# Four layers in one kernel: one adapter stage that hosts two pieces of the gains, conditions behind sums, loads inside other stages

**Trace summary.** The page is one execution under the profiler, slowest core; times in us unless marked ns, Lnnn a source line. Parts: engine busy times, 40 slices in busy tenths (PEclk is TensorE's granted clock), DMA queues, the critical chain, the costliest instruction groups (busy, mean ns, idle before and its releaser), DMA issues. The chain is left out here.

```text
span 1571.2 us, 17417 instructions
## 1 busy us (share of the span) xinstructions
PE 1045.5 (67%) x5542; PEld 665.0 (42%) x5546; DVE 975.2 (62%) x1980; ACT 568.1 (36%) x1337; POOL 350.4 (22%) x288
## 2 busy tenths in 40 slices
PE   0176675398798888987566767026176875599855
PEld 0144343233455455544343554013165554466433
DVE  7659997226888999888546224746844332244366
ACT  5225654102555456556441430111022220145453
POOL 0000000003222322221003750620177772000031
PEclk9968875589999999999778988666598997799988
DMA  9300000300100100000053972025076774200000
GB/s 375 128 2 2 2 2 1 135 0 8 40 2 14 41 1 14 1 0 1 31 205 106 340 252 93 1 74 188 26 234 206 236 230 171 78 3 3 1 0 28
DMA packets 46781, 128.55 MB, mean 82 GB/s; under 512 B 8419, under 2 KB 14267, under 8 KB 44483
## 3 DMA queue, kind: packets, MB, share of 16 engines
q1 hardware_dynamic: 35939, 95.96, 17.5%
q0 software_dynamic: 10752, 31.47, 6.3%
HBM read 94.77 MB, written 32.90 MB: 81 GB/s over the span
## 5 line engine op out<-in xcount | busy, mean ns | idle before, releaser
L1311 POOL DMA_INDIRECT l_moe_got<-routed_rows,l_moe_get x96 | 99.5, 1037 | 247.3 <-DVE l_moe_get L1572 218.7
L1137 POOL TENSOR_TENSOR l_attn_k<-tok 128x512 f32<-128x512 f32 x32 | 51.6, 1612 | 376.8 <-DVE tok L1164 376.8
L1586 DVE CAST l_moe_put<-l_moe_got 64x1 uint32<-64x1 f32 (+1 forms) x128 | 19.3, 151 | 156.2 <-ACT l_moe_half L1480 98.6
L1377 PE MATMUL l_moe_banks<-l_moe_xsT,l_moe_wt 128*88 128x128 f32 (+1 forms) x768 | 110.2, 291 | 0.0
L1320 POOL DMA_INDIRECT routed_out<-l_moe_y,l_moe_put x96 | 96.4, 1004 | 39.0 <-issue 23.8
L1473 ACT ACTIVATE l_moe_xsT<-l_moe_banks 128x256 f32<-128x256 f32 x96 | 36.7, 382 | 175.4 <-PE l_moe_banks L1366 175.2
L1377 PEld LDWEIGHTS l_moe_banks<-l_moe_xsT,l_moe_wt 128*88 128x88 f32 (+1 forms) x768 | 99.7, 183 | 0.5 <-issue 0.4
L1104 ACT ACTIVATE l_attn_probs<-l_attn_banks,l_attn_bias 128x128 f32<-128x128 f32 (+1 forms) x128 | 52.8, 420 | 125.4 <-DVE l_attn_bias L1175 125.2
L1366 PE MATMUL l_moe_banks<-ident,l_moe_got 128*128 128x128 f32 x192 | 44.4, 316 | 68.5 <-DMA l_moe_got<-routed_rows,l_moe_get 65.9
L304 DVE TENSOR_TENSOR_SCAN gains_f<-gains_dec,gains_f 128x256 f32<-128x256 f32 x128 | 89.2, 756 | 0.3
L1164 DVE TENSOR_TENSOR tok<-l_attn_banks,l_attn_sin 64x512 f32<-64x512 f32 x128 | 88.1, 688 | 1.7
(11 more groups left out here) (335 smaller groups left out, 2653.0 us busy)
## 6 DMA issues: line engine op xcount, KB each, us to landing
l_moe_wt<-in_l_w_e SPq DMA_DIRECT2D x64, 304.0 KB, 3.7
l_moe_wt<-in_l_w_e SPq DMA_DIRECT2D x32, 512.0 KB, 5.1
routed_out<-arrivals_zeros SPq DMA_DIRECT2D x28, 512.0 KB, 14.8
l_moe_wt<-routed_out SPq DMA_DIRECT2D x8, 1024.0 KB, 4.9
l_moe_wt<-routed_out SPq DMA_DIRECT2D x8, 768.0 KB, 6.2
l1a_w_q<-in_l_w_q SPq DMA_DIRECT2D x4, 512.0 KB, 5.7
l1a_w_k<-in_l_w_k SPq DMA_DIRECT2D x4, 512.0 KB, 7.0
l1a_w_v<-in_l_w_v SPq DMA_DIRECT2D x4, 512.0 KB, 7.5
```

Of the source, the lines that this page charges most:

```text
L1137: pool.tensor_tensor(qk["qk".index(kind)][:, u % 2, h, :], straight[:, n % 2, :], crossed[:, n % 2, :], ALU.add).then_inc(s_pos, 1)
L1311: pool.indirect_dma_start(got[:, u % RING, :], None, routed.rows, bass.IndirectOffsetOnAxis(ap=get[:, u:u + 1], axis=0)).then_inc(gathered ...
L1377: last = pe.matmul(banks[0:rows_i, 2 + u % 2, n * P:(n + 1) * P], wt[:, u % ring, at:at + rows_i], xsT[:, u % 2, ct, :], start=ct == 0, st ...
```

**Old kernel.**

| | us |
|---|---|
| median of 3 runs (lowest to highest) | 1583.0 (1580.49 to 1585.79) |
| the profiled execution: its own time / its span | 1572.53 / 1571.2 |
| TensorE matmul busy in the span | 1045.5 (67%) |
| VectorE busy | 975.2 (62%) |
| ScalarE busy | 568.1 (36%) |
| GpSimd busy | 350.4 (22%) |
| mean granted TensorE clock | 0.848 of full speed |

**Task.**

```
def condition(r, k, v, w, u, time_emb):                  # eight times, k = v = the side input
    tf = sigmoid(sum(time_emb))
    decay = exp(-exp(w)) * (0.5 + 0.5 * tf)
    ek, ekv = exp(min(k, 30)), exp(min(k, 30)) * v
    nf, df = scans in time of ekv and ek:  a = a * decay + ...
    nb, db = the same scans backward
    euk = exp(min(u + k, 30))
    gain = (nf + nb - ekv + euk * v) / max(df + db - ek + euk, 1e-8)
    return sigmoid(r) * gain * (0.8 + 0.2 * tf)

def adapter_ffn(x, A, Bw, Wg):                           # layer 0, 8 experts of rank 64
    prob = softmax(x @ Wg.T);  gate = argmax(prob)
    h = einsum('nd,erd->ner', x, A) * one_hot(gate)
    return einsum('ner,eor->no', h, Bw) * 4 * prob[gate]

x = x + attention_16_small_heads(condition(x, ...))      # layer 0
x = x + adapter_ffn(condition(x, ...))
x = x + attention_16_wide_heads(condition(x, ...))       # layer 1
x = x + routed_experts(condition(x, ...))
x = x + attention_over_the_batch(condition(x, ...))      # layer 2
x = x + routed_experts(condition(x, ...))
x = x + attention_16_small_heads(condition(x, ...))      # layer 3
x = x + swiglu_ternary(condition(x, ...))
```

**Modification.**

- The gates, the inner product and the product down become one stage, `adapters`. Its inner product comes ahead of the gates and is kept by ScalarE; the gates are spread over four groups of 32 partitions and multiplied onto it. Between its own steps it runs two pieces of the gains in eight shares, so the wide attention hosts six.
- Both attentions spread the hosted steps over their leading steps as well, not from the first slot alone.
- `Condition` applies the next condition behind the sum of the stage before, quarter by quarter (layer 0's second, layer 1's first, layer 2's second, layer 3's second). The conditions that stay stages of their own are four.
- Weights are issued inside other stages, and awaited there; the blocks that only started or awaited them are gone. The loads of layer 3's weights stand behind the ring of expert weights in layer 2's routed experts. The output is stored in quarters inside the last product.

```diff
+    def share(self, n, slots):
+        return range(n * self.steps() // slots, (n + 1) * self.steps() // slots)
...
+    def issue(self, sp):
+        for (tile, source), loaded in zip(self.pairs, self.loaded):
+            sp.dma_start(tile, source).then_inc(loaded, 16)
...
+            sp.wait_ge(loaded, 16)
...
-                    if beside is not None and step >= 0:
-                        for n in range(step * beside.steps() // SLOTS, (step + 1) * beside.steps() // SLOTS):
+                    if beside is not None:
+                        for n in beside.share(step - steps.start, len(steps)):
                             beside.scalar(act, n)
...
+QUARTERS = [(o, h) for h in range(NT // HALF) for o in range(CT)]
+class Condition:
...
+    def __init__(self, st, m, i, tok, fetched):
+        self.m, self.i, self.tok, self.fetched = m, i, tok, fetched
...
+        self.sig = st.sb("sig", [P, CT, NT])
+        self.tp = st.ps("tp", [P, TT, C]) if tok else None
+        self.s_sig, self.s_h, self.s_rows = (st.sem(n) for n in ("condition_sig", "condition_h", "condition_rows"))
+    def scalar(self, act, s_x):
+        m, per = self.m, TT * HALF // NT
+        def keep(h):
+            act.wait_ge(self.s_rows, h + 1)
+            act.activation(m.tok[:, h * per:(h + 1) * per, :], self.tp[:, h * per:(h + 1) * per, :], ACT.Copy)
+        act.preload_act_table(ACT.Sigmoid)
+        for n, (o, h) in enumerate(QUARTERS):
+            t = slice(h * HALF, (h + 1) * HALF)
+            act.wait_ge(s_x, n + 1)
+            act.activation(self.sig[:, o, t], m.xT[:, o, t], ACT.Sigmoid).then_inc(self.s_sig, 1)
+        if self.tok:
+            for h in range(NT // HALF):
+                keep(h)
+    def vector(self, dve, n):
+        m, (o, h) = self.m, QUARTERS[n]
+        t = slice(h * HALF, (h + 1) * HALF)
+        if n == 0 and self.fetched is not None:
+            dve.wait_ge(self.fetched, 16)
+        dve.wait_ge(self.s_sig, n + 1)
+        dve.tensor_tensor(m.hT[:, o, t], self.sig[:, o, t], m.gain[:, self.i, o, t], ALU.mult).then_inc(self.s_h, 1)
+    def tensor(self, pe):
+        m, per = self.m, TT * HALF // NT
+        for h in range(NT // HALF if self.tok else 0):
+            pe.wait_ge(self.s_h, CT * (h + 1))
+            for j in range(h * per, (h + 1) * per):
+                for ct in range(CT):
+                    last = pe.transpose(self.tp[:, j, ct * P:(ct + 1) * P], m.hT[:, ct, j * P:(j + 1) * P], m.ident[:, :])
+            last.then_inc(self.s_rows, 1)
+def add_product(nc, m, name, w, x, bias=None, mean=None, out=None, condition=None, tok=False, fetched=None):
     kts = w.shape[1]
     with Stage(nc, name) as st:
         acc = st.ps("acc", [P, CT, NT])
-        s_sum, own_dve = st.sem("sum"), st.sem("own_dve")
+        s_sum, own_dve, s_added, s_stored = (st.sem(n) for n in ("sum", "own_dve", "added", "stored"))
         scaled = st.sb("scaled", [P, 2, HALF])
+        behind = None if condition is None else Condition(st, m, condition, tok, fetched)
         with nc.Block() as block:
+            @block.sync
+            def _(sp):
+                if out is not None:
+                    for n, (o, h) in enumerate(QUARTERS):
+                        t = slice(h * HALF, (h + 1) * HALF)
+                        sp.wait_ge(s_added, n + 1)
+                        sp.dma_start(out[:, o, t], m.xT[:, o, t]).then_inc(s_stored, 16)
+                    sp.wait_ge(s_stored, 16 * len(QUARTERS))
             @block.tensor
             def _(pe):
...
+                for o, h in QUARTERS:
+                    t = slice(h * HALF, (h + 1) * HALF)
+                    for k in range(kts):
+                        last = pe.matmul(acc[:, o, t], w[:, k, o * P:(o + 1) * P], x[:, k, t],
+                                         start=k == 0, stop=k == kts - 1)
+                    last.then_inc(s_sum, 1)
+                if behind is not None:
+                    behind.tensor(pe)
+            @block.scalar
+            def _(act):
+                if behind is not None:
+                    behind.scalar(act, s_added)
             @block.vector
             def _(dve):
                 own = Tally(dve, own_dve)
...
+                for n, (o, h) in enumerate(QUARTERS):
+                    t = slice(h * HALF, (h + 1) * HALF)
+                    dve.wait_ge(s_sum, n + 1)
+                    if mean is not None:
+                        own.link(dve.scalar_tensor_tensor(out=scaled[:, n % 2], in0=acc[:, o, t], scalar=mean,
+                                                          in1=m.inv_row[:, t], op0=ALU.mult, op1=ALU.mult))
+                        dve.tensor_tensor(m.xT[:, o, t], m.xT[:, o, t], scaled[:, n % 2], ALU.add).then_inc(s_added, 1)
+                    else:
+                        dve.scalar_tensor_tensor(out=m.xT[:, o, t], in0=acc[:, o, t], scalar=bias[:, o:o + 1],
+                                                 in1=m.xT[:, o, t], op0=ALU.add, op1=ALU.add).then_inc(s_added, 1)
+                    if behind is not None and n:
+                        behind.vector(dve, n - 1)
+                if behind is not None:
+                    behind.vector(dve, len(QUARTERS) - 1)
...
+def adapters(nc, m, name, w, condition, issue, beside):
+    halves = [slice(h * HALF, (h + 1) * HALF) for h in range(2)]
+    pieces = [(h, g) for h in range(2) for g in range(4)]
     with Stage(nc, name) as st:
...
+        spread = st.sb("spread", [P, TT, 4, 32])
...
-        s_moved = [st.sem("moved_by_dve"), st.sem("moved_by_act")]
-        banks = [(g, h) for g in range(4) for h in range(2)]
+        gateT, inner = st.sb("gateT", [P, NT]), st.sb("inner", [P, 4, NT])
+        banks = st.ps("banks", [P, 8, HALF])
+        logits = banks[:, 0, 0:TT * L0_E].rearrange("p (t e) -> p t e", e=L0_E)
+        raw, turned = banks[:, 1:3, :], banks[:, 3:5, :].rearrange("p b t -> p (b t)")
+        wide = [[banks[:, b, :] for b in (5, 6, 7, 0)], [banks[:, b, :] for b in (1, 2, 3, 4)]]
+        down = [banks[:, b, :] for b in (5, 6, 7, 0)]
+        behind = Condition(st, m, condition, False, None)
+        (own_dve, s_cleared, s_logits, s_shift, s_exp, s_gate, s_turned, s_raw, s_moved, s_wide, s_inner, s_sum,
+         s_added) = (st.sem(n) for n in ("own_dve", "cleared", "logits", "shifted", "exp", "gate", "turned", "raw", "raw_moved",
+                                         "wide", "inner", "sum", "added"))
+        s_copied = [st.sem(f"copied{h}") for h in range(2)]
         with nc.Block() as block:
+            @block.gpsimd
+            def _(pool):
+                pool.memset(spread[:, :, :, :], 0.0).then_inc(s_cleared, 1)
+            @block.sync
+            def _(sp):
+                for weights in issue:
+                    weights.issue(sp)
             @block.tensor
             def _(pe):
+                def multiply(n):
+                    h, g = pieces[n]
+                    if n >= 2:
+                        pe.wait_ge(s_moved, n - 1)
+                    for ct in range(CT):
+                        last = pe.matmul(raw[:, n % 2, :], w.w_a[:, ct, g * P:(g + 1) * P], m.hT[:, ct, halves[h]],
+                                         start=ct == 0, stop=ct == CT - 1)
+                    last.then_inc(s_raw, 1)
+                def widen(h):
+                    pe.wait_ge(s_copied[h], 1)
+                    if h:
+                        pe.wait_ge(s_copied[0], 1)
+                        pe.wait_ge(s_moved, len(pieces))
+                    for g in range(4):
+                        of = slice(32 * g, 32 * g + L0_E)
+                        last = pe.matmul(wide[h][g], w.select[of, :], gateT[of, halves[h]], start=True, stop=True)
+                    last.then_inc(s_wide, 1)
                 for j in range(TT):
                     for ct in range(CT):
-                        last = pe.matmul(logits[:, j, :], m.hT[:, ct, j * P:(j + 1) * P], w_g[:, ct, :],
+                        last = pe.matmul(logits[:, j, :], m.hT[:, ct, j * P:(j + 1) * P], w.w_g[:, ct, :],
                                          start=ct == 0, stop=ct == CT - 1)
                 last.then_inc(s_logits, 1)
+                for n in range(4):
+                    multiply(n)
                 pe.wait_ge(s_gate, 1)
                 for j in range(TT):
-                    last = pe.transpose(turned[:, j * P:(j + 1) * P], ex[:, j, :], m.ident[:, :])
+                    last = pe.transpose(turned[:, j * P:(j + 1) * P], spread[:, j, :, :].rearrange("p q e -> p (q e)"), m.ident[:, :])
                 last.then_inc(s_turned, 1)
...
+                multiply(4)
+                multiply(5)
+                widen(0)
+                multiply(6)
+                multiply(7)
+                widen(1)
+                for n, (o, h) in enumerate(QUARTERS):
+                    pe.wait_ge(s_inner, 4 * (h + 1))
+                    for k in range(4):
```

(151 more changed lines are left out.)

166 lines of the change are left out of this document (48 added, 118 removed).

**Effect.** The kernel now needs 5.8% less time.

| | before | after |
|---|---|---|
| median (lowest to highest) of 4 runs, us | 1584.39 (1580.49 to 1587.06) | 1493.28 (1488.17 to 1496.71) |
| ratio, with its 95% interval | | 0.9424 (0.9386 to 0.9462) |
| traced execution, span, us | 1571.2 | 1489.3 |
| mean granted TensorE clock | 0.848 | 0.861 |

What follows compares the result with a forecast made beforehand. VectorE was taken to bound the small attention with hosted pieces; in the wide attention VectorE and TensorE were both busy about 358 of 419 us. Gains 26 + 12 + 2 + 25 + 16 + 3 = 84; 1583 - 84 = 1499 us, range 1476 to 1523.

Steps and rivals of the forecast that it cites:

- Borders: Between stages: conditions and loads at layers 0 and 2 credited 15 and 10 us, three other places 16 together.
- The two waits that the forecast started from: VectorE's waits ahead of the second conditions: 12.98 us in layer 0, 9.42 in layer 2; credited 15 and 10.
- Wide attention: Two hosted pieces taken out free 42 us of VectorE; 26 credited, as half the slots are bound elsewhere.
- Adapters: The adapter stage takes in 42 us of pieces beside its own 17; about 60 against 61.30, 2 us gained.
- Leading steps: Small attention: spreading its six hosted pieces over the leading steps, where VectorE is idle, gains about 12 us.
- Store in quarters: Output store split into quarters: 3 us gained.
- The strongest way to a slower time: Hosted steps add 42 us in the adapters, wide attention gives nothing back, late loads use up borders: about 1590; slower 0.02.

**Why the prediction was right, and where its terms were not.**

The forecast was 1499 us in a range of 1476 to 1523; measured were 1493.28, a ratio of 0.9424 (0.9386 to 0.9462).

- **Main cause.** The time came from idle time at the borders between stages (47 of the 82 us between the two traces) and from VectorE work taken out of the wide attention (31.5 us), which the merged adapter stage could take in without growing. Two edits show the borders' two parts: with three conditions (second of layers 0, 2 and 3) as stages of their own again the kernel took 1512.05 us and those borders grew by 17.6 us; with the loads in blocks of their own it took 1513.48 us and the borders ahead of layer 0's logits and of the routers of layers 1 and 2 grew by 23.3 us. Together 41 us, against 39.5 that these four borders lost.
- **Borders, forecast 41 us (15 and 10 for the second conditions of layers 0 and 2, 16 for the rest).** The mechanism held: a condition's sigmoid and product behind each quarter of the sum, and a queue that issues while others work. The size was 47 us: 13.6, 13.0, and 20.6 in the other four borders. The border of layer 2's second condition was put too low, 10 for 13.0 us, by the wait of VectorE alone (9.42 us). From the last addition to the last product of the condition it went from 11.8 to 1.4 us, and the transposes and copies behind it, whose first half now starts under the sum, from 5.1 to 2.5. The two waits that the forecast started from (12.98 and 9.42 us) were for a good part issues of loads: with the loads put apart again layer 0's border grew by 8.7 us, with its condition put apart by 3.3; layer 2's by 6.8 and 8.0.
- **Wide attention, forecast 26 of 42 us.** Moving the two pieces is worth 24.9 us: with them put back the stage took 410.64 us instead of 385.78. The remaining 6.6 of the 31.5 us lie between eight pieces from the first slot on (417.27, the kernel before) and eight spread over the leading steps (410.64); at six pieces the spread gave nothing (384.91 without, 385.78 with), which would fit a bound that had moved by then, though no run shows that by itself. Two further pieces taken out gave 11.9 us, half as much. The Trainium skill ("Perfetto Trace Analysis", section "Identifying the Most-Contended Engine") says that matmul busy share isn't a good measure of TensorE's headroom. No run here decides it: in its middle the engine was busy 301.30 of 327 us, and the 11.9 us that the stage still had to give are less than the 25.7 us in which it was idle there.
- **Adapters, forecast 61.30 to about 60.** Measured 65.16 to 61.07 (the forecast's 61.30 begin some 4 us into the logits), by two moves that nearly cancel: one stage instead of four, with the two pieces put back in the wide attention, took 44.24 us, 20.9 less, and the pieces put 16.8 us back. The forecast added VectorE's work, 42 us of pieces to 17 of its own, and came out right by luck: the pieces took 35 us there, VectorE was busy 47.06 us in all, and 14 us of waits made up the difference. No run took the merge alone back. Of its 20.9 us some 11.7 are TensorE's products that widen the gates: sixteen took 14.0 us at a granted clock of 0.50, one every 0.88 us, and in the merged stage, where the gates lie in four groups of 32 partitions, two times eight take 1.14 us each at 1.00, one every 0.14 us. The clock changed by a factor of two and the pace by six, so by these numbers the layout has a share beside the clock; no run changes one without the other. One line of each (kernel before; merged stage without pieces):

```profile
308.60 14.02 PE L885 MATMUL l_gates_wide<-l_gates_gateT,l0f_select 8*128 8x512 f32 x16 [1.31 <-DVE l_gates_gateT L916]
```
```profile
303.93 1.14 PE L972 MATMUL l_adapters_banks<-l_adapters_gateT,l0f_select 8*128 8x512 f32 x8 [0.78 <-ACT l_adapters_inner L1006]
```

Of the 16.8 us that the pieces cost, 12.0 lie at the stage's end: behind its last product TensorE waits 14.46 us for the wide attention's first matmul, without the pieces 2.43. The stage's own additions, which the next stage needs, stand behind the last hosted steps in VectorE's order. No run tries another order. (Kernel after; merged stage without pieces.)

```profile
332.57 3.75 PE L1165 MATMUL l_attn_banks<-hT,l1a_w_k 128*128 128x512 f32 x4 [14.46 <-PEq L944]
```
```profile
321.43 1.96 PE L1165 MATMUL l_attn_banks<-hT,l1a_w_k 128*128 128x512 f32 x4 [2.43 <-PEq L944]
```

- **Leading steps (those ahead of an attention's first slot), forecast 12.** This term was put too high. Without the spread the kernel took 1501.21 us, 8 more, and the small attention 180 to 182 us instead of 169 to 177. By the means about 7 us belong to the spread; but the same code moved by 8 us between executions, and with the granted clock at 0.73 in both the stage took 179.57 without the spread and 177.20 with it.
- **Store in quarters, forecast 3.** 2.4 us.
- **What the sum didn't have.** Layer 3's attention was 8.2 us longer in the trace of after (133.39 us, granted clock 0.86). That isn't the change's: in six other kernels with the same code for it, the one before among them, the stage took 123.0 to 126.8 us at 0.91 to 0.95. All other stretches together were 5.2 us longer, without a cause found. The terms of the sum gained 95 us between the two traces, where 84 were forecast, and these two took 13 back; that the whole came so close is in part luck.
- **The strongest way to a slower time,** that hosted steps hold up the adapters for the full 42 us with nothing given back, was true in part at its first step (16.8 us) and false at its second, as the wide attention gave 24.9 back.

**What to carry to other kernels.**

A block that only issues transfers costs the queue's issue time on every engine (8 issues: 6.2 us, three such blocks 23 us here); put the issues into a stage that has an idle queue, and a small step behind the quarters of the product that feeds it. Background work moved into a stage with idle time isn't free even at 27% busy: measure the stage without it (44 us against 61) and set that against what the stage that it leaves gives back, which fell from the first pair of pieces to the second (24.9, then 11.9 us). Look also at where the guest's last steps stand: here 12.0 of its 16.8 us came at the end of the stage, where the host's own last additions queue behind them.

**What the runs showed of the hardware.**

A hosted piece costs VectorE less where GpSimd is quiet. Its backward scans average 670 ns in the adapters and 842 ns in the wide attention in the kernel after; all steps of a piece sum to 21.2 us in the wide attention before (169.4 us for eight) and 17.4 in the adapters. Two pairs of the same scan, and GpSimd's addition at the time of the second (VectorE, then GpSimd in order of time, kernel after):

```profile
381.71 1.25 DVE L304 TENSOR_TENSOR_SCAN gains_f<-gains_dec,gains_f 128x256 f32<-128x256 f32 x2
...
387.90 2.30 DVE L304 TENSOR_TENSOR_SCAN gains_f<-gains_dec,gains_f 128x256 f32<-128x256 f32 x2
```
```profile
387.95 1.70 POOL L1265 TENSOR_TENSOR l_attn_q<-tok 128x512 f32<-128x512 f32 x1 [0.91 <-DVE tok L1292]
```

The pair that meets the addition takes 2.30 instead of 1.25 us. The second of its two scans is the slow one (1.69 us beside 0.69), and it ends 0.55 us behind the addition. Of the 48 scans in the wide attention 40 took 0.66 to 0.69 us and 8 took 1.69; each of the 8 met an addition of about 1.70 and ended 0.55 us behind it, so the mean of 842 ns mixes two durations. The Trainium skill ("SBUF — State Buffer", section "SBUF: two separate sides") tells of a port pair that a VectorE operation with two SBUF inputs and a GpSimd operation that reads SBUF hold in turn, each for a whole instruction; the trace agrees, with 1.05 us added to the scan pair that met an addition of 1.70 us, which is itself longer than most (1.26 to 1.29 in 34 of 64).

Layer 3's attention begins at a low granted clock (0.50 is 1.2 GHz), and when it rises varies. Stretches of the kernel after, then of the one with the two pieces back in the wide attention:

```profile
1277.00:1287.00 10.00, 8.05 (x19) 5.50 (x21) 0.00 (x0) 1.68 (x4) 1.90 (x2) 0.50 0.00 1
1287.00:1297.00 10.00, 10.00 (x31) 6.74 (x28) 2.58 (x4) 0.84 (x2) 0.00 (x0) 0.50 0.01 2
```
```profile
1294.00:1304.00 10.00, 7.98 (x31) 6.06 (x32) 1.29 (x2) 1.68 (x4) 2.01 (x2) 0.85 0.00 1
1304.00:1314.00 10.00, 9.09 (x55) 5.96 (x53) 4.88 (x9) 2.09 (x6) 0.00 (x0) 1.00 0.01 2
```

In the first the engine stays at 0.50 through ten fully busy us (31 matmuls), in the second it is at 1.00 by then (55 matmuls). The code is the same, and TensorE stands idle for 6.65 us right ahead of the stage in both; why the clock came up so much later in one wasn't settled.
